# A selective-scan input stage rebuilt by quarters: convolution from PSUM, taps on TensorE, ScalarE ordered by function

## The chip, the cores and the metric

One core of one Trainium2 chip runs the whole program. The metric is the device time of one execution in microseconds (us); smaller is better. The time before is the median of three runs.

## The reference, cut to what matters

A small network runs over 64 sequences of 32 tokens (2048 tokens, 128 features): cross attention, self attention, a mixture of experts, a second cross attention, a Mamba block with a ternary feed-forward part, and a second mixture of experts. The change lies in the Mamba block, in what stands ahead of its scan:

```python
u, res = jnp.split(x @ in_proj_w.T, 2, axis=-1)          # 128 -> 2 * 256
u_c = jnp.pad(jnp.transpose(u, (0, 2, 1)), ((0, 0), (0, 0), (D_CONV - 1, 0)))
u_c = jax.lax.conv_general_dilated(u_c, conv_w[:, None, :], (1,), 'VALID',
          dimension_numbers=('NCH', 'OIH', 'NCH'), feature_group_count=D_INNER) + conv_b[None, :, None]
u = jax.nn.silu(jnp.transpose(u_c, (0, 2, 1)))           # four taps along a sequence
x_dbl = u @ x_proj_w.T                                   # 256 -> 64 + 16 + 16
dt, Bm, Cm = jnp.split(x_dbl, [DT_RANK, DT_RANK + D_STATE], axis=-1)
delta = jax.nn.softplus(dt @ dt_proj_w.T + dt_proj_b)    # 64 -> 256
A = -jnp.exp(A_log)
...                                                      # the scan, over delta, delta*u, Bm, Cm
y = y * jax.nn.silu(res)                                 # the gate
```

The feed-forward part that follows rounds its weights to three levels by their mean absolute value; that mean and the rounding are computed in the same stage.

## The kernel before

The program is a row of stages. Each stage is one block in which the five engines run lists of their own, held together by semaphores; at the end of a block all engines meet. Before the Mamba block `norm_stage` (tag `ssm_n`) adds, normalizes and transposes the tokens into `QT` (features on partitions, 2048 tokens along the row). During it SyncE issues the Mamba weights' loads (`ssm_weights`); the semaphore `s_w` counts the small ones, `s_wo` those of the output and feed-forward weights.

`ssm_in_stage` (tag `si`) prepares the scan. The 256 inner channels are two halves `h` of 128 partitions; the 2048 tokens are four quarters `q` of 512 (`Q` = 4, `NQ` = 512), which is one PSUM bank. TensorE projects 16 blocks (u of two halves, then the gate of two halves, by four quarters) through four banks (L1477). ScalarE copies u to SBUF (L1510) and takes the gate's SiLU (L1512). VectorE waits for a whole half, and convolves it with one multiplication (L1561) and three multiply-adds on shifted views (L1564), all in SBUF. ScalarE takes SiLU of each half (L1515). TensorE then forms `x_dbl` by quarters, when both halves are there (L1485), ScalarE copies it out (L1520), and VectorE splits its 32 rows for B and C into a rounded part and a rest (L1579, L1580). TensorE forms the step sizes z, by half and quarter (L1499); ScalarE copies z with its bias (L1525) and takes its absolute value (L1526), and by whole halves exp(-|z|) (L1529), a scaled copy (L1531) and ln(1 + exp) (L1533). VectorE adds a short series for small exponentials: a mask (L1594), three multiply-adds (L1597), a predicated copy (L1599); then max(z, 0) + ln (L1601). The product delta * u is made by GpSimd for half 0 (L1550) and VectorE for half 1 (L1604).

GpSimd fills the selector by one memset (L1540) and two selections (L1544), and VectorE casts it (L1571). VectorE reduces the feed-forward weights (L1575) and rounds them (L1583 to L1589). GpSimd also clears the semaphores of earlier stages, without an instruction that the busy time counts.

`ssm_scan_stage` (tag `ss`) then makes 64 steps: VectorE multiplies (L1709) and scans (L1716), ScalarE makes the decay (L1689), GpSimd multiplies by C (L1748), TensorE sums (L1666); at the end of a block VectorE adds the skip term from PSUM (L1723). It isn't edited. Next comes the block that holds `ssm_out_part`, where GpSimd first clears semaphores and then writes a constant (L1797).

Of the kernel before, what the change touches and what calls it, by code (L numbers as in the profile page):

```python
# [1413 lines left out]
def ssm_weights(nc, ctx, ins):  # L1414

    sb, ps, sem = place(nc, ctx, "ssmw")
    v = {"W": sb("in_T", [D, 2 * DI]), "WX": sb("x_T", [P, 2, RANK + 2 * NS]), "WD": sb("dt_T", [RANK, DI]),
         "cw": sb("conv_w", [P, 2, 4]), "cb": sb("conv_b", [P, 2]), "db": sb("dt_b", [P, 2]),
# [4 lines left out]
    def first(sp):  # L1423
        sp.dma_start(v["W"][:], ins["in_proj_T"]).then_inc(s_w, 16)
        sp.dma_start(v["WX"][:], ins["x_proj_T"].rearrange("(h p) n -> p h n", p=P)).then_inc(s_w, 16)
        sp.dma_start(v["WD"][:], ins["dt_proj_T"]).then_inc(s_w, 16)
        sp.dma_start(v["cw"][:], ins["conv_w"].rearrange("(h p) n -> p h n", p=P)).then_inc(s_w, 16)
        with nc.allow_non_contiguous_dma(reason="one value per partition"):
            sp.dma_start(v["cb"][:], ins["conv_b"].rearrange("(h p) -> p h", p=P)).then_inc(s_w, 16)
            sp.dma_start(v["db"][:], ins["dt_proj_b"].rearrange("(h p) -> p h", p=P)).then_inc(s_w, 16)  # L1430
# [11 lines left out]
def ssm_in_stage(nc, w, v, old):  # L1442
# [5 lines left out]
    with ExitStack() as ctx:  # L1448
        sb, ps, sem = place(nc, ctx, "si")
        W, WX, WD, cw, cb, db, s_w = (v[k] for k in ("W", "WX", "WD", "cw", "cb", "db", "s_w"))  # L1450
        XD = sb("x_dbl", [RANK + 2 * NS, T])
        pre = v["delta"]
        z = v["du"]
        neg = sb("neg_abs", [P, 2, T])
        tiny = sb("tiny", [P, 2, T])
        mask = sb("mask", [P, 2, T], mybir.dt.uint8)
        bank = ps("proj", [P, 4, NQ])
        xb = ps("x_ps", [P, 2, NQ])
        zb = ps("z_ps", [P, 2, NQ])
        s_mm, s_out, s_dve, s_conv, s_u, s_xm, s_xd, s_zm, s_z, s_neg, s_e, s_ln, s_a, s_sp = (  # L1460
            sem(n) for n in ("proj_ps", "proj", "chain", "conv", "u", "x_ps", "x_dbl", "z_ps", "z",
                               "neg_abs", "exp", "ln", "a", "softplus"))
        s_sel, s_p, s_one, s_wsum, s_wm = (sem(n) for n in ("selector", "pool", "ones", "w_abs_sum", "w_sum_ps"))
# [3 lines left out]
        ones = sb("ones", [P, P])  # L1467
        with nc.Block() as block:
            @block.tensor
            def _(pe):  # L1470
                pe.wait_ge(s_w, 128)
                for m in range(4):
                    for q in range(Q):
                        n = 4 * m + q
                        if n >= 4:
                            pe.wait_ge(s_out, n - 3)
                        pe.matmul(bank[:, q, :], W[:, m * P:(m + 1) * P], w["QT"][:, q * NQ:(q + 1) * NQ],  # L1477
                                  start=True, stop=True).then_inc(s_mm, 1)
                for q in range(Q):
                    c = slice(q * NQ, (q + 1) * NQ)  # L1480
                    pe.wait_ge(s_u, 2)
                    if q >= 2:
                        pe.wait_ge(s_xd, q - 1)
                    for h in range(2):
                        last = pe.matmul(xb[0:RANK + 2 * NS, q % 2, :], WX[:, h, :], v["u"][:, h, c], start=(h == 0),  # L1485
                                         stop=(h == 1))
                    last.then_inc(s_xm, 1)

                pe.wait_ge(s_one, 1)
                pe.wait_ge(s_wsum, 1)  # L1490
                pe.wait_ge(s_out, 16)
                pe.matmul(bank[:, 0, 0:3], ones[:], wsum[:], start=True, stop=True).then_inc(s_wm, 1)
                for h in range(2):
                    for q in range(Q):
                        n = 4 * h + q
                        pe.wait_ge(s_xd, q + 1)
                        if n >= 2:
                            pe.wait_ge(s_z, n - 1)
                        pe.matmul(zb[:, n % 2, :], WD[:, h * P:(h + 1) * P], XD[0:RANK, q * NQ:(q + 1) * NQ],  # L1499
                                  start=True, stop=True).then_inc(s_zm, 1)  # L1500

            @block.scalar
            def _(act):

                for m in range(4):
                    for q in range(Q):
                        c = slice(q * NQ, (q + 1) * NQ)
                        act.wait_ge(s_mm, 4 * m + q + 1)
                        if m < 2:
                            act.activation(pre[:, m, c], bank[:, q, :], ACT.Copy).then_inc(s_out, 1)  # L1510
                        else:
                            act.activation(v["gate"][:, m - 2, c], bank[:, q, :], ACT.Silu).then_inc(s_out, 1)  # L1512
                for h in range(2):
                    act.wait_ge(s_conv, h + 1)
                    act.activation(v["u"][:, h, :], v["u"][:, h, :], ACT.Silu).then_inc(s_u, 1)  # L1515
                act.activation(v["a"][:], v["a"][:], ACT.Exp).then_inc(s_a, 1)
                for q in range(Q):
                    c = slice(q * NQ, (q + 1) * NQ)
                    act.wait_ge(s_xm, q + 1)
                    act.activation(XD[:, c], xb[0:RANK + 2 * NS, q % 2, :], ACT.Copy).then_inc(s_xd, 1)  # L1520
                for h in range(2):
                    for q in range(Q):
                        c = slice(q * NQ, (q + 1) * NQ)
                        act.wait_ge(s_zm, 4 * h + q + 1)
                        act.activation(z[:, h, c], zb[:, q % 2, :], ACT.Identity, bias=db[:, h:h + 1])  # L1525
                        act.activation(neg[:, h, c], zb[:, q % 2, :], ACT.Abs, bias=db[:, h:h + 1]).then_inc(s_z, 1)  # L1526

                    act.wait_ge(s_z, 4 * h + 4)
                    act.activation(neg[:, h, :], neg[:, h, :], ACT.Exp, scale=-1.0).then_inc(s_e, 1)  # L1529
                    act.wait_ge(s_e, h + 1)  # L1530
                    act.activation(tiny[:, h, :], neg[:, h, :], ACT.Copy, scale=-0.25).then_inc(s_neg, 1)  # L1531

                    act.activation(v["delta"][:, h, :], neg[:, h, :], ACT.Ln, bias=1.0).then_inc(s_ln, 1)  # L1533

            @block.gpsimd
            def _(pool):

                pool.memset(ones[:], 1.0).then_inc(s_one, 1)
                sel = v["sel32"]
                pool.memset(sel[:], 0.0).then_inc(s_p, 1)  # L1540
                pool.wait_ge(s_p, 1)
                for o in (64, 96):
                    s = sel[o:o + 2 * NS]
                    last = pool.affine_select(out=s, in_=s, compare_op=ALU.not_equal, fill=1.0, base=0,  # L1544
                                              pattern=[[-1, 2 * NS], [0, P]], channel_multiplier=1)
                last.then_inc(s_sel, 1)
                clear(pool, old)

                pool.wait_ge(s_sp, 1)
                pool.tensor_tensor(v["du"][:, 0, :], v["delta"][:, 0, :], v["u"][:, 0, :], ALU.mult)  # L1550

            @block.vector
            def _(dve):
                link = chain(dve, s_dve)
                dve.wait_ge(s_w, 128)
                u3 = [v["u"][:, h, :].rearrange("p (b l) -> p b l", l=L) for h in range(2)]
                x3 = [pre[:, h, :].rearrange("p (b l) -> p b l", l=L) for h in range(2)]
# [675 lines left out]
```

## Time and profile before

| what | value |
|---|---|
| median of 3 runs | 1691.99 us (1688.39 to 1700.39) |
| profiled execution | 1693.84 us, its span 1692.0 us |
| busy share of the span | TensorE 79%, VectorE 67%, ScalarE 51%, GpSimd 50% |
| mean granted TensorE clock | 0.888 of full speed |

The span is that of one profiled execution on the core; the profiled execution's own time contains what lies around the span. Busy shares are averages over all stages, and the stages differ widely, so the stage's own stretch has to be read. In all views below times are us from the span's start; PE is TensorE, DVE VectorE, ACT ScalarE, POOL GpSimd, SP SyncE.

### The profile page before, as it was taken

Reading aid. Unit: us, or ns where it says so; the run is one execution under the profiler, and the core shown is the slowest. Engines: PE = TensorE matmul, PEld = TensorE weight load, DVE = VectorE, ACT = ScalarE, POOL = GpSimd, SP = SyncE. Lnnn points to the kernel's source line nnn. Section 1 sums busy time; section 2 is a strip of 40 time slices with the busy share of each in tenths; the row PEclk is TensorE's granted clock in tenths of the full one; section 3 lists DMA queues with packets and bytes.
Section 4 is the critical chain, followed back from the end, with each engine's and each line's share of the span. In section 5 each row is a group of like instructions: output and inputs, shape, how many; then the busy total and the mean of one; then the engine's idle time right before and its main releaser. Section 6 shows DMA issues by size and latency. Waiting matters only on the chain. (4 is left out here: it accounts for less than half of the span.)

```text
span 1692.0 us, 28348 instructions
## 1 busy us (share of the span) xinstructions
PE 1343.6 (79%) x8131; PEld 1038.2 (61%) x8134; DVE 1125.3 (67%) x2407; ACT 869.9 (51%) x2059; POOL 849.4 (50%) x968
## 2 busy tenths in 40 slices
PE   5999999574883699999999999753877784627994
PEld 4888898363662599999999999411222233324663
DVE  5777775645336476676776676578999995874444
ACT  4777776441322466666666666464545454721221
POOL 4454553322664466665665665403666663023552
PEclk8999999676996799999999999865999997557997
DMA  3222221420112100000000000100000002020113
GB/s 84 61 67 65 66 65 38 101 77 21 44 44 69 45 22 19 18 21 18 20 20 16 20 21 2 33 0 1 0 1 0 0 0 100 1 75 24 37 37 90
DMA packets 91971, 61.07 MB, mean 36 GB/s; under 512 B 13554, under 2 KB 86135, under 8 KB 91888
## 3 DMA queue, kind: packets, MB, share of 16 engines
q1 hardware_dynamic: 86320, 50.60, 10.9%
q0 software_dynamic: 4992, 9.32, 2.1%
q8 instruction: 41, 0.67, 0.2%
q14 instruction: 42, 0.34, 0.1%
q10 hardware_dynamic: 576, 0.13, 0.0%
HBM read 43.19 MB, written 17.73 MB: 36 GB/s over the span
## 5 line engine op out<-in xcount | busy, mean ns | idle before, releaser
L633 POOL TENSOR_TENSOR x_probs<-x_probs,x_recip_den 128x578 f32<-128x578 f32 (+1 forms) x192 | 213.6, 1112 | 226.2 <-DVE x_recip_den L541 226.2
L1748 POOL TENSOR_TENSOR ss_states_c<-ss_states,ss_c_rows 128x1024 f32<-128x1024 f32 x64 | 151.3, 2365 | 96.3 <-DVE ss_states L1716 86.2
L1666 PE MATMUL ss_y_ps<-ss_states_c,all_ident 128*128 128x512 f32 x256 | 137.3, 662 | 44.5 <-POOL ss_states_c L1748 35.5
L310 PE MATMUL x_probs_T_ps<-all_ident,x_probs 128*96 128x128 f32 (+2 forms) x1152 | 159.8, 275 | 11.7 <-POOL x_probs L633 4.8
L424 ACT ACTIVATE x_probs_T_hi<-x_probs_T_ps 97x768 fp32r<-97x768 f32 x128 | 103.9, 811 | 101.6 <-PE x_probs_T_ps L310 101.6
L560 DVE TENSOR_TENSOR x_probs_T_lo<-x_probs_T_ps,x_probs_T_hi 97x768 fp32r<-97x768 f32 x128 | 122.5, 957 | 48.8 <-ACT x_probs_T_hi L424 46.2
L310 PEld LDWEIGHTS x_probs_T_ps<-all_ident,x_probs 128*96 128x96 f32 (+2 forms) x1152 | 134.6, 137 | 26.8 <-issue 12.0
L1716 DVE TENSOR_TENSOR_SCAN ss_states<-ss_decay,ss_drive 128x1024 f32<-128x1024 f32 x64 | 146.0, 2282 | 0.0
L415 ACT ACTIVATE x_probs<-x_scores,x_neg_max 128x289 f32<-128x289 f32 x256 | 125.8, 500 | 4.5 <-DVE x_neg_max L534 3.0
L323 PE MATMUL x_values_ps<-x_probs_T_hi,x_ctx_rows_hi 96*128 96x256 f32 (+1 forms) x384 | 119.1, 310 | 1.2 <-DVE x_probs_T_lo L560 0.8
L275 PE MATMUL x_keys_T_ps<-all_QT,all_M 128*128 (+1 forms) x768 | 109.7, 289 | 13.0 <-PEq L735 6.6
L275 PEld LDWEIGHTS x_keys_T_ps<-all_QT,all_M 128*128 128x128 f32 x768 | 100.1, 202 | 16.1 <-issue 7.4
L1666 PEld LDWEIGHTS ss_y_ps<-ss_states_c,all_ident 128*128 128x128 f32 x256 | 46.3, 201 | 101.4 <-POOL ss_states_c L1748 53.0
L323 PE MATMUL x_values_ps<-x_probs_T_lo,x_ctx_rows_hi 96*128 96x256 f32 (+1 forms) x384 | 108.3, 282 | 0.0
L323 PE MATMUL x_values_ps<-x_probs_T_hi,x_ctx_rows_lo 96*128 96x256 f32 (+1 forms) x384 | 108.1, 281 | 0.0
L429 ACT ACTIVATE x_values_T<-x_values_ps 128x256 f32<-128x256 f32 x192 | 74.3, 387 | 58.6 <-PE x_values_ps L323 58.6
L323 PE MATMUL x_values_ps<-x_probs_T,x_ctx_rows 96*128 96x256 f32 (+1 forms) x384 | 98.4, 392 | 2.0 <-ACT all_O L434 1.4
L534 DVE TENSOR_REDUCE x_neg_max<-x_scores 128x2 f32<-128x578 f32 x128 | 94.5, 739 | 0.5 <-PE x_scores L292 0.5
L1689 ACT ACTIVATE ss_decay<-ssmi_delta,ssmw_a 128x496 f32<-128x496 f32 x128 | 81.6, 669 | 21.9 <-DVE ss_states L1716 21.9
L1709 DVE TENSOR_TENSOR ss_drive<-ssm_du,ss_b_ps 128x1024 f32<-128x1024 f32 x64 | 78.1, 1221 | 13.8 <-PE ss_b_ps L1649 8.3
L1696 ACT ACTIVATE ss_c_rows<-ss_c_ps 128x512 f32<-128x512 f32 x64 | 38.2, 596 | 92.2 <-POOL ss_states_c L1748 67.6
L292 PE MATMUL x_scores<-x_keys_T_hi,x_folded_q_hi 128*128 128x290 f32 x256 | 82.2, 321 | 0.3 <-ACT x_probs L415 0.3
(427 smaller groups left out, 3600.7 us busy)
## 6 DMA issues: line engine op xcount, KB each, us to landing
x_ctx_rows<-in_ctx SPq DMA_DIRECT2D x64, 96.0 KB
kv_a<-x_normed_rows SPq DMA_DIRECT2D x64, 96.0 KB
x_ctx_rows<-kv_a SPq DMA_DIRECT2D x64, 96.0 KB
moe1w_w_in_T<-in_moe_w_in_T SPq DMA_DIRECT2D x8, 512.0 KB, 6.9
x_ctx_rows<-in_ctx SPq DMA_DIRECT2D x64, 32.5 KB
kv_b<-x_normed_rows SPq DMA_DIRECT2D x64, 32.5 KB
x_ctx_rows<-kv_b SPq DMA_DIRECT2D x64, 32.5 KB
moe0w_w_in_T<-in_moe_w_in_T SPq DMA_DIRECT2D x8, 256.0 KB, 3.8
```

What stands on the lines that cost most here:

```text
L275: last = pe.matmul(Hp[:, h * P:(h + 1) * P], w["M"][:, 4 * n + h, :], rhs, start=True, stop=True)
L292: last = pe.matmul(S[par(j)][:, r, 0:KW], lhsT, KT[b][:, i % 2, :], start=(n == 0), stop=(n == len(PAIRS) - 1))
L310: last = pe.transpose(Tp[0:rows[c], o // 512, o % 512:o % 512 + P], Pr[:, par(j), r, cols[c]:cols[c] + rows[c]], w["ident"][:])
L323: last = pe.matmul(Zp[:, 0:256], CV[a][0:rows[c], i % (NB if first else 4), c, :], PT[b][0:rows[c], par(j), c, :], start=(c == 0 and n == ...
L415: last = act.activation(Pr[:, par(j), r, :], src[:, r, 0:KEYS], ACT.Exp, bias=NM[:, par(j), r:r + 1], accum_out=DEN[:, par(j), r:r + 1])
L424: act.activation(PT[0][:, par(j)], src, ACT.Copy).then_inc(s_pt if first else s_phi, 1)
L534: dve.tensor_reduce(NM[:, par(j), :], src[:, :, 0:KEYS], AX.X, ALU.max, negate=True).then_inc(s_max, 1)
L560: dve.tensor_tensor(PT[1][:, par(j)], src, PT[0][:, par(j)], ALU.subtract).then_inc(s_pt, 1)
L633: pool.tensor_tensor(Pr[:, par(j)], Pr[:, par(j)], RD[:, par(j), :].rearrange("p (r o) -> p r o", o=1).to_broadcast([P, 2, KEYS]), ALU.mul ...
L1666: last = pe.matmul(Yp[:, h, :], w["ident"][:], HC[:, i % 2, h, :], start=(n == 0), stop=(n == NS - 1))
L1716: dve.tensor_tensor_scan(flat(H[:, i % 2]), flat(dA[:, i % 2]), flat(dB[:, i % 2]), 0.0, ALU.mult, ALU.add).then_inc(s_h, 1)
L1748: pool.tensor_tensor(HC[:, i % 2], H[:, i % 2], both(cs[:, i % 2, :]), ALU.mult).then_inc(s_hc, 1)
```

## The change

`ssm_in_stage` is written anew by quarters.

- TensorE projects only six u blocks for VectorE: quarters 1 to 3 of both halves (`ORDER`, banks by `PROJ`). VectorE convolves them straight from PSUM into `u` (`conv`), without the bias, which ScalarE's SiLU now adds.
- The first quarter is convolved by TensorE: VectorE makes four copies of the projection weights, each scaled by a tap (`Ws`), and four products on shifted views add up in PSUM; ScalarE takes SiLU from there. For this the taps are also loaded broadcast to all partitions (512 KB).
- The bias of the step sizes becomes a 65th row of the weights against a row of ones (a one-row memset by GpSimd). ScalarE takes |z| and max(z, 0) of both halves of a quarter in one instruction each.
- The series starts from ScalarE's Square; VectorE has two multiply-adds and a mask for a quarter, then the predicated copy and an addition.
- B and C rows: ScalarE writes the rounded part, VectorE subtracts from PSUM.
- ScalarE sums the absolute feed-forward weights, preloads the SiLU table, and does its work in the order SiLU, Exp, Ln, SiLU; the gate's eight products and SiLUs go to the end.
- GpSimd multiplies delta * u for quarters 0 to 2 and VectorE for quarter 3; the clears of semaphores follow GpSimd's products. The selector is written without memset and cast. The rounded weights get a tile of their own, where before they overlaid `QT`.

```diff
+        sp.dma_start(v["cw"][:, :, :].rearrange("p o s -> p (o s)"), ins["conv_w"].rearrange("o s -> (o s)").rearrange(
+            "(o n) -> o n", o=1).to_broadcast([P, 4 * DI])).then_inc(s_w, 16)
...
             @block.tensor
+                def conv(h):
+                    pe.wait_ge(s_tap, h + 1)
+                    dst, src = seqs(ub[:, CONV[h], :]), seqs(w["QT"][:, quarter(0)])
+                    for s in range(4):
+                        last = pe.matmul(dst[:, :, s:], Ws[:, s, h * P:(h + 1) * P], src[:, :, 0:L - s],
+                                         start=(s == 0), stop=(s == 3))
...
+                project(0)
+                conv(0)
+                project(1)
+                project(2)
+                conv(1)
+                pe.wait_ge(s_one, 3)
+                pe.wait_ge(s_wsum, 3)
+                pe.matmul(zb[:, 0, 0:3], ones[:], wsum[:], start=True, stop=True).then_inc(s_wm, 1)
+                project(3)
+                x_dbl(0)
+                project(4)
+                pe.wait_ge(s_wr, 1)
+                step_sizes(0)
+                x_dbl(1)
+                project(5)
+                step_sizes(1)
+                x_dbl(2)
+                step_sizes(2)
+                x_dbl(3)
+                step_sizes(3)
+                for n in range(2 * Q):
+                    gate(n)
...
             @block.scalar
+                silu(0, 0, CONV[0])
...
+                silu(3, 1)
+                exp(0)
+                exp(1)
+                x_rows(2)
                 act.activation(v["a"][:], v["a"][:], ACT.Exp).then_inc(s_a, 1)
+                act.wait_ge(s_one, 3)
+                square(0)
+                z_parts(2)
+                x_rows(3)
+                square(1)
+                exp(2)
+                z_parts(3)
+                exp(3)
+                log(0)
+                log(1)
+                square(2)
+                log(2)
+                square(3)
+                log(3)
+                for n in range(2 * Q):
+                    act.wait_ge(s_gm, n + 1)
+                    act.activation(v["gate"][:, n // Q, quarter(n % Q)], ub[:, 1 + n % 2, :],
+                                   ACT.Silu).then_inc(s_g, 1)
...
             @block.gpsimd
+                for q in range(Q - 1):
+                    pool.wait_ge(s_sp, q + 1)
+                    pool.tensor_tensor(v["du"][:, :, quarter(q)], v["delta"][:, :, quarter(q)],
+                                       v["u"][:, :, quarter(q)], ALU.mult)
                 clear(pool, old)
...
             @block.vector
+                def conv(n):
+                    q, h = ORDER[n]
+                    dve.wait_ge(s_pm, n + 1)
+                    src, dst = seqs(ub[:, PROJ[q, h], :]), seqs(v["u"][:, h, quarter(q)])
+                    link(dve.tensor_scalar(dst, src, v["cwp"][:, h, 3:4], None, ALU.mult))
+                    for s in (1, 2):
+                        link(dve.scalar_tensor_tensor(out=dst[:, :, s:], in0=src[:, :, 0:L - s],
+                                                      scalar=v["cwp"][:, h, 3 - s:4 - s], in1=dst[:, :, s:],
+                                                      op0=ALU.mult, op1=ALU.add))
...
+                def softplus(q):
+                    delta = v["delta"][:, :, quarter(q)]
+                    dve.wait_ge(s_ln, q + 1)
+                    link(dve.copy_predicated(delta, mask[:, q % 2], tiny[:, q % 2]))
+                    dve.tensor_tensor(delta, delta, v["du"][:, :, quarter(q)], ALU.add).then_inc(s_sp, 1)
...
+                series(1)
+                softplus(0)
+                softplus(1)
+                series(2)
+                softplus(2)
+                series(3)
+                softplus(3)
+                dve.wait_ge(s_sp, Q)
+                dve.tensor_tensor(v["du"][:, :, quarter(Q - 1)], v["delta"][:, :, quarter(Q - 1)],
+                                  v["u"][:, :, quarter(Q - 1)], ALU.mult)
```

In the two new orders, ScalarE's `x_rows(q)` copies 64 rows and then 32 rows of `x_dbl` out, `z_parts(q)` takes |z| and max(z, 0), `square(q)` waits for the softplus of quarter q - 2 (`s_sp`), and TensorE's `x_dbl(q)` and `step_sizes(q)` wait for the SiLUs and for the copied rows. VectorE's `series(q)` is the two multiply-adds with the mask between them.

## Rows read from the trace of the kernel before

**Rows 1.** Timeline of the stage's first and last instructions: start, duration, engine, line

```profile
1085.09 16.70 PE L1477 MATMUL si_proj<-all_QT,ssmw_in_T 128*128 128x512 f32 x32 [0.94 <-PEq L735]
...
1162.21 2.29 DVE L1604 TENSOR_TENSOR ssm_du<-ssmi_delta,ssmi_u 128x2048 f32<-128x2048 f32 x1
1164.77 1.28 ACT L1689 ACT_TABLE_LOAD   x1 [13.73 <-PEq L1468]
```

**Rows 2.** Busy time by stretch: length, then PE, PEld, DVE, ACT, POOL, PEclk, DMA

```profile
1085.00:1114.00 29.00, 16.71 (x33) 7.08 (x33) 21.52 (x9) 14.43 (x20) 12.21 (x4) 0.74 0.00 0
1114.00:1144.00 30.00, 20.74 (x34) 7.02 (x34) 21.27 (x18) 21.86 (x28) 0.00 (x0) 0.67 0.00 0
1144.00:1165.00 21.00, 0.19 (x1) 0.23 (x2) 19.39 (x9) 7.21 (x5) 4.51 (x1) 0.50 0.00 0
1165.00:1408.00 243.00, 192.85 (x384) 70.03 (x384) 223.93 (x136) 119.73 (x193) 158.66 (x68) 0.93 0.00 0
```

**Rows 3.** Waits in the stage: who waited for whom, us, times, longest

```profile
PE si_x_ps L1485 <- ACT ssmi_u L1515: 12.2, 1, 12.2
...
DVE ssmi_u L1561 <- ACT ssmi_delta L1510: 9.3, 1, 9.3
```

**Rows 4.** VectorE's groups in the stage: busy us, mean ns

```profile
L1599 DVE COPY_PREDICATED ssmi_delta<-si_mask,si_tiny 128x2048 f32<-128x2048 uint8 x2 | 4.9, 2434 | 0.1
```

**Rows 5.** Three lines of the scan: durations in ns, least/median/most

```profile
L1709 DVE TENSOR_TENSOR ss_drive<-ssm_du,ss_b_ps x64: 1215/1221/1222, 1165.6 to 1395.7; 128x1024 f32<-128x1024 f32 x64
...
L1748 POOL TENSOR_TENSOR ss_states_c<-ss_states,ss_c_rows x64: 2337/2366/2380, 1171.3 to 1401.5; 128x1024 f32<-128x1024 f32 x64
...
L1723 DVE SCALAR_TENSOR_TENSOR ssm_du<-ssmi_u,ssmw_D,ss_y_ps x8: 723/743/748, 1232.4 to 1406.6; 128x512 f32<-128x512 f32 x8
```

**Rows 6.** VectorE beside GpSimd in the stage: line summaries (ns) and timeline

```profile
1088.86 8.61 POOL L1544 TENSOR_SCALAR_AFFINE_SELECT ssmt_sel<-ssmt_sel 32x4096 f32<-32x4096 f32 x2 [0.15 <-POOL ssmt_sel L1540]
...
L1561 DVE TENSOR_SCALAR ssmi_u<-ssmi_delta,ssmw_conv_w,ssmw_conv_b x2: 1339/1436/1534, 1092.2 to 1103.9; 128x2048 f32<-128x2048 f32 x2
...
L1564 DVE SCALAR_TENSOR_TENSOR ssmi_u<-ssmi_delta,ssmw_conv_w,ssmi_u x6: 2152/2219/5726, 1093.8 to 1109.8; 128x1984 f32<-128x1984 f32 x2, 128x1920 f32<-128x1920 f32 x2, 128x1856 f32<-128x1856 f32 x2
...
1144.94 4.51 POOL L1550 TENSOR_TENSOR ssm_du<-ssmi_delta,ssmi_u 128x2048 f32<-128x2048 f32 x1 [47.48 <-DVE ssmi_delta L1601]
...
1145.91 4.63 DVE L1594 TENSOR_SCALAR si_mask<-si_neg_abs 128x2048 uint8<-128x2048 f32 x1 [1.05 <-ACT si_neg_abs L1529]
...
L1594 DVE TENSOR_SCALAR si_mask<-si_neg_abs x2: 1228/2932/4635, 1131.2 to 1145.9; 128x2048 uint8<-128x2048 f32 x2
```

**Rows 7.** ScalarE's groups in the stage

```profile
L1510 ACT ACTIVATE ssmi_delta<-si_proj 128x512 f32<-128x512 f32 x8 | 4.8, 597 | 6.0 <-PE si_proj L1477 6.0
```

**Rows 8.** ScalarE's timeline around a table load

```profile
1131.17 1.91 ACT L1531 ACTIVATE si_tiny<-si_neg_abs 128x2048 f32<-128x2048 f32 x1
1133.10 1.28 ACT L1533 ACT_TABLE_LOAD   x1
1134.39 1.91 ACT L1533 ACTIVATE ssmi_delta<-si_neg_abs 128x2048 f32<-128x2048 f32 x1
```

**Rows 9.** Busy time by stretch, for TensorE's clock (first pair: PE busy)

```profile
1090.00:1092.00 2.00, 2.00 (x5) 0.89 (x4) 0.00 (x0) 1.07 (x2) 2.00 (x1) 0.85 0.00 0
1092.00:1102.00 10.00, 9.79 (x23) 3.99 (x21) 9.65 (x4) 7.88 (x14) 5.41 (x2) 1.00 0.00 1
...
1125.00:1128.00 3.00, 2.24 (x5) 0.59 (x4) 2.92 (x4) 2.88 (x6) 0.00 (x0) 1.00 0.00 0
1128.00:1131.00 3.00, 2.82 (x4) 1.11 (x4) 2.84 (x5) 2.97 (x4) 0.00 (x0) 0.52 0.00 0
```

**Rows 10.** The last weight load: SyncE's issue, and time to landing

```profile
1078.20 0.43 SPq L1436 DMA_DIRECT2D ssmw_ffn_w<-in_down_T  x1
...
ssmw_ffn_w<-in_down_T SPq DMA_DIRECT2D x1, 256.0 KB, 3.7
```

**Rows 11.** GpSimd's first write behind the clears of a later block

```profile
1412.53 0.10 POOL L1797 MEMSET moe_n_round<- 128x1 f32 x1 [2.73 <-issue]
```

More of the change, by code:

```diff
@@ L1470, in _, with project @@
             def _(pe):
[L1471 to L1483, printed above, removed]
+                def project(n):
+                    q, h = ORDER[n]
+                    if n == 2:
+                        pe.wait_ge(s_dc, 1)
+                    if n == 3:
+                        pe.wait_ge(s_dc, 2)
+                    if n == 4:
+                        pe.wait_ge(s_si, 4)
+                    if n == 5:
+                        pe.wait_ge(s_dc, 3)
+                    pe.matmul(ub[:, PROJ[q, h], :], W[:, h * P:(h + 1) * P], w["QT"][:, quarter(q)], start=True,
+                              stop=True).then_inc(s_pm, 1)
@@ new lines, in conv, with x_dbl @@
+                def conv(h):
[4 more added lines that the diff above has]
+                                         start=(s == 0), stop=(s == 3))
+                    last.then_inc(s_cm, 1)
+                def x_dbl(q):
+                    pe.wait_ge(s_si, (4, 4, 6, 8)[q])
+                    wait(pe, s_lo, q - 1)
@@ L1491, in _, with step_sizes @@
[L1491 to L1500, printed above, removed]
+                def step_sizes(q):
+                    pe.wait_ge(s_xd, q + 1)
+                    wait(pe, s_zr, q)
+                    for h in range(2):
+                        last = pe.matmul(zb[:, h, :], WD[:, h * P:(h + 1) * P], XD[:, quarter(q)], start=True,
+                                         stop=True)
+                    last.then_inc(s_zm, 1)
@@ new lines, in gate @@
+                def gate(n):
+                    if n == 0:
+                        pe.wait_ge(s_si, 8)
+                    wait(pe, s_g, n - 1)
+                    m = 2 + n // Q
+                    pe.matmul(ub[:, 1 + n % 2, :], W[:, m * P:(m + 1) * P], w["QT"][:, quarter(n % Q)], start=True,
+                              stop=True).then_inc(s_gm, 1)
+                pe.wait_ge(s_w, 144)
+                project(0)
+                conv(0)
+                project(1)
+                project(2)
@@ L1521, in _, with silu @@
[L1521 to L1533, printed above, removed]
+                def silu(q, h, bank=None):
+                    dst = v["u"][:, h, quarter(q)]
+                    act.activation(dst, dst if bank is None else ub[:, bank, :], ACT.Silu,
+                                   bias=cb[:, h:h + 1]).then_inc(s_si, 1)
@@ new lines, in _ @@
+                act.wait_ge(s_w, 144)
+                act.wait_ge(v["s_wo"], 64)
+                act.activation(junk[:, 0:2], cb[:], ACT.Silu).then_inc(s_a, 1)
+                act.wait_ge(s_a, 1)
+                for k in range(3):
+                    wait(act, s_wsum, k)
+                    act.activation(junk[:], raw[:, k, :], ACT.Abs, accum_out=wsum[:, k:k + 1]).then_inc(s_wsum, 1)
+                act.wait_ge(s_cm, 1)
+                silu(0, 0, CONV[0])
+                act.wait_ge(s_dc, 1)
```

197 lines of the change are left out of this document (111 added, 86 removed).

## The prediction

> **What bounds the kernel now.** One core runs a row of stages, each closed by a meeting of all engines, so a stage is worth its own length and nothing else. I read the busy time by stretch first: the stage that is rewritten lies between the last transposes of the norm and the scan. It begins with the first projection at 1085.09 and ends with VectorE's product at 1162.21, which lasts 2.29; the scan's first instruction stands at 1164.77 [rows 1]. That is 79.7 us of 1692.0, 4.7%, and all that this change can win lies there. The scan behind it keeps VectorE busy for 223.9 of 243 us and is not edited [rows 2].
>
> Inside the stage the same view shows three phases: 21.5 of 29 us of VectorE, then ScalarE and VectorE both at some 21 of 30, then VectorE alone at 19.4 of 21 [rows 2]. The waits say why nothing overlaps: VectorE waits 9.3 us for four evictions of a half before it convolves, TensorE 12.2 us for the convolutions and SiLUs of both halves [rows 3]. The chain runs on whole halves: evict, convolve, SiLU, project, step sizes, softplus. Splitting it by quarters should overlap its first two phases; the last, VectorE's softplus tail, is the one to watch.
>
> **Prices.** VectorE: 2048 elements with two SBUF inputs cost 2.29 [rows 1]; 1024 elements 1.22, and 512 with one input from PSUM 0.74 [rows 5]. The predicated copy is 2.43 for 2048 [rows 4], so I take 1.37 for 1024; the mask, 1.23 undisturbed for 2048 [rows 6], becomes 0.69. A quarter's convolution of a half is four instructions of 464 to 512 elements from PSUM: 2.8 us. ScalarE: 0.60 for 512 [rows 7] and 1.91 for 2048 [rows 8], so 1.03 for 1024; a table load 1.28 [rows 8]. TensorE: at full clock 23 passes in 9.8 us [rows 9], 0.43 a pass; a float32 product of 512 columns is two passes, 0.86, and at half clock 1.71.
>
> **Part by part, with t from 1085.1.**
> Removed: eight evictions of the projection, the split of z into an Identity and an Abs by halves, the cast of the selector on VectorE, the weights' reduction on VectorE (now three ScalarE sums under TensorE's first products), one Exp and one Ln load. Moved: eight gate SiLUs and their products from the front to the end.
>
> *Front, t 0 to 25.* TensorE: project 0 cold to 1.8, four taps of half 0, the clock rising near 5.3 as before (the stretch at 1090 to 1092 shows 0.85 [rows 9]), done 7.0; project 1 to 7.8, project 2 to 8.7, four taps of half 1 to 12.1, the weight sum, project 3 to 13.3. VectorE: eight scaled tap weights of 128 columns, not in the trace; between 0.15 (the pace of a bare fixed cost: 1.22 less 1024 elements at the rate 2.29 gives for 2048) and 0.35 each, I take 0.28, 2.2 us, hidden behind project 0 for half 0. Then convolutions at 2.3 to 5.1 and, after project 1, back to back 8.2 to 16.6. ScalarE's fourth SiLU ends at 13.1, so x_dbl 0 runs 13.3 to 15.0, step sizes 0 from 16.9 (they wait for the weight sum's reading on VectorE, queued behind four convolutions) to 18.6, x_dbl 1 to 20.3, project 5 to 21.2, VectorE's last convolution to 24.4. ScalarE is then the queue: SiLU, rows, z parts 0 (19.0 to 21.1), rows 1, SiLU, z parts 1 to 25.9, the last SiLU 26.5.
>
> *Middle, to 46.* Exp's table load 27.8, two Exps 29.9, rows 2 31.0. Rows 2 stand behind the Exps on ScalarE, and TensorE's step sizes 2 wait for them from 25.1 to 30.5. Such an idle costs the clock: in the kernel before it was full at 1125 to 1128, with TensorE busy 2.24 of 3 us, and at 0.52, the lower of its two levels, in the 3 us after it [rows 9]. Cold, step sizes 2 take to 33.9 and x_dbl 3 to 37.3; z parts 2 end 36.4, rows 3 38.8, square 1 and Exp 2 40.9, z parts 3 43, Exp 3 44.0, Ln's load 45.3, Ln 0 46.4. Warm it is 3.1 us less. VectorE's weight rounding and first series lie in its own idle here and cost nothing.
>
> *Tail.* From Ln 0 all is VectorE's: softplus of a quarter 1.37 + 1.22 = 2.6, a series 1.22 + 0.69 + 1.22 = 3.1. Left are four softplus, two series and one product: 10.4 + 6.2 + 1.2 = 17.8, to t 64.2. But GpSimd multiplies three quarters meanwhile. Two pairs of rows show what that does: the mask issued at 1145.91, under GpSimd's product of 1144.94 to 1149.45, took 4.63 instead of 1.23; of the six taps, the one issued under the selector's building took 5.73, its likes 2.15 to 2.22 [rows 6]. VectorE stood until GpSimd's instruction ended. A quarter's product on GpSimd has 2.37 [rows 5], and VectorE is never idle in the tail, so each of the three stops it for 2.3: 6.9 us more, to t 71.1. On VectorE itself they would cost 1.2 each. ScalarE's own end: square 3 waits for the second softplus (53.9), Ln 3 56.0, SiLU's load 57.3, eight gates with TensorE cold at the start, 66.7 to 69.2. Gates are hidden by VectorE while the stops hold; without the stops, the gates become the end at 62 to 67. The semaphore clears now follow GpSimd's last product: clears of the next such place took 2.73 [rows 11], and VectorE has over 5 us left then. Nothing.
>
> With 0.3 for the meeting the stage is 71.4 long against 79.7: 8.3 us less.
> *Two rules against the rows.* The first step of a half's convolution took 1.34 to 1.53 from SBUF [rows 6]; from PSUM it takes four times 0.74, 1.4 to 1.6 us more over a half, less than the 3.5 us by which the stopped tap was longer. The taps from PSUM have one SBUF input, as the scan's 1.22 has, which stays at 1.22 beside GpSimd's 2.37 [rows 5]: I stretch none of them. The Trainium skill, "VectorE: DVE Perf Modes", section "Rules for kernel authors", speaks against the change: it would copy a matmul's output from PSUM to SBUF first where many operations follow on it.
>
> Of table loads, the Trainium skill, "ScalarE: Activation LUTs", section "What ACT_TABLE_LOAD costs", gives some 2.66 us with a drain, by which the two loads on the path would add 2.8 us. The rows show the load at 1133.10, right behind the end at 1133.08, and the next activation at 1134.39 [rows 8]: no room for a drain, and 1.28 is what I use.
>
> *Loads.* One more transfer (0.5 us of SyncE's issue, 512 KB broadcast) stands ahead of the weights. The last of them was issued at 1078.20 and took 3.7 [rows 10], 3.2 us before the stage. At the end of the range it is late by 1; I take 0.
>
> *Below and above.* Unseen are Relu and Abs in SiLU's table and Square in Ln's. The range is 0 to 8 loads of 1.28, 0 to 10 us; Abs and Identity after Ln needed none, nor did Copy anywhere, so I take 0. The scan may begin with a warmer TensorE: 0 to -1, I take 0. Profiled execution: 1693.84 - 8.3 = 1685.5; it lies 1.8 above the median of 1692.0, so the time predicted is 1684.
>
> **Rivals.**
> 1. *No stops* (GpSimd's products slip in without holding VectorE): tail 64.2, gates 62 to 67, stage 64.5 to 67; with the warm middle 61.5. Against it: both pairs in rows 6. For it: GpSimd asks while VectorE holds, and its turn may fall in VectorE's waits. 1692 - 13 to - 18: 1674 to 1679. Chance 0.2.
> 2. *The clock is lost early.* TensorE's gaps at 15.9 and 21.2 resemble what it had before 1128 [rows 9]. Step sizes 0, x_dbl 1 and project 5 then run cold, 4.3 us more, of which some 3.5 reach ScalarE's queue: 1687 to 1688. Chance 0.2.
> 3. *Slower: TensorE cold through the whole stage.* 38 products instead of 32, 1.71 each: the front's order gives project 5 at 34.3, z parts 1 at 40.3, Ln 0 at 62.4, the end at 87: 1692 + 8 = 1700. It turns slower where more than about 8 us of TensorE's work on the path runs cold beyond what I have. Against it: before, products back to back ran at 1.00 [rows 9]. Chance 0.06, with table loads by function (the same price) in it.
> 4. *The split buys nothing*, since ScalarE's queue, not VectorE, orders the front, with small waits of 0.3 at each of some twenty handovers: +5, 1689. Chance 0.12.
> My forecast has the rest, 0.42.
>
> **How the numbers follow.** About 1% (17 us) is what a measurement of this kernel can tell from no change. A gain of 17 needs a stage under 63: only the warm end of rival 1, with what I may have priced too high, 0.13. Slower by 17 takes more than rival 3 gives, 0.02. The range runs from the upper half of rival 1 to rival 4 with a margin for the loads, 1674 to 1694; outside are the warmest case and rival 3.
>
> **What the profile after should show.** Scan's first instruction near 1156.5. Convolutions of 2.8 with none stretched while the selector is built. First Ln at 1085 + 43 to 46. In the tail one VectorE instruction in each of three stretches at 3 to 3.6 us where 1.2 is its own time. TensorE idle near 1110 to 1115 and at half clock after it. Gates ending before VectorE. I am wrong if the tail has no stretched instruction, if a table load stands before Relu or Square, or if VectorE waits in the tail.

## The result and the profile after

The changed kernel took 1681.35 us (median of 13 runs, 1674.36 to 1687.84) against 1691.99 for the kernel before (13 runs, 1687.7 to 1700.39). The ratio is 0.9936 with a 95% interval of 0.992 to 0.9951: 0.6% faster, 8 to 13.5 us. The prediction was 1684 in a range of 1674 to 1694.

The profiled execution took 1686.9 us, its span 1685.2. The stage's marks on TensorE and ScalarE, from the timeline (start, duration, engine, line):

```profile
1091.00 2.05 PE L1502 MATMUL si_u_ps<-all_QT,ssmw_in_T 128*128 128x512 f32 x2 [0.94 <-PEq L735]
...
1091.02 1.28 ACT L1605 ACT_TABLE_LOAD   x1 [0.33 <-PEq L735]
1115.89 1.28 ACT L1589 ACT_TABLE_LOAD   x1
1134.32 1.28 ACT L1600 ACT_TABLE_LOAD   x1
1146.01 1.28 ACT L1650 ACT_TABLE_LOAD   x1
1160.55 1.28 ACT L1832 ACT_TABLE_LOAD   x1 [4.34 <-PEq L1488]
```

The five loads cut the stage by function: SiLU, Exp, Ln, SiLU for the gates, and Exp of the scan. From 1091.0 to 1160.55 it is 69.5 us; before it was 79.7 [rows 1]. So 10.2 us come from the stage, where 8.3 were forecast. The rest of the two spans differs by +5.9 ahead of the stage (it begins at 1091.0 instead of 1085.1) and by -2.6 behind it (527.2 and 524.6 us from the scan's start to the end). Nobody edited those stages; only the Mamba weights' loads, issued during the norm, are now one large transfer more. In later profiles of kernels with the same code ahead of it the stage begins anywhere from 1082.0 to 1091.0. That is why stages are compared below, and medians only beside them.

The same view by stretch, for the three parts (length, PE, PEld, DVE, ACT, POOL, PEclk), answers to [rows 2]:

```profile
1091.00:1116.00 25.00, 22.80 (x50) 9.30 (x50) 21.86 (x38) 15.36 (x25) 9.87 (x6) 0.94 0.00 0
1116.00:1134.30 18.30, 13.90 (x16) 4.83 (x16) 10.27 (x13) 13.61 (x16) 0.00 (x0) 0.56 0.00 0
1134.30:1160.60 26.30, 8.13 (x14) 2.83 (x13) 23.20 (x15) 13.48 (x17) 9.75 (x3) 0.69 0.00 0
```

The front is full on TensorE and VectorE, the middle on nobody, and the tail is VectorE's, 23.2 of 26.3 us. Over the whole stage VectorE is busy for 55.3 us where it was 62.1, and idle for 14.2 where it was 17.6. So some two thirds of the gain, 6.7 us, are work that VectorE no longer has (among it the selector's cast of 2.3, the weights' reduction of 1.8 and one of three multiply-adds of the series, against 2.5 for the new tap weights), and 3.4 are better overlap. No run separates the split into quarters from the rest of the rewriting.

*The front.* Under the selector's building, VectorE's convolution steps (timeline; a row with x2 holds two instructions) keep their own length, 0.70 to 0.75:

```profile
1093.48 7.73 POOL L1663 TENSOR_SCALAR_AFFINE_SELECT ssmi_sel<-si_nil 32x4096 fp32r<-32x4096 f32 x2 [0.15 <-POOL si_x_dbl L1660]
...
1094.19 1.49 DVE L1684 SCALAR_TENSOR_TENSOR ssmi_u<-si_u_ps,ssmw_conv_taps,ssmi_u 128x496 f32<-128x496 f32 x2
1095.71 0.70 DVE L1687 SCALAR_TENSOR_TENSOR ssmi_u<-si_u_ps,ssmw_conv_taps,ssmi_u 128x464 f32<-128x464 f32 x1
```

*The middle.* TensorE's timeline, then its clock by stretch:

```profile
1113.13 1.88 PE L1519 MATMUL si_x_ps<-ssmi_u,ssmw_x_T 128*96 128x512 f32 x4
1119.72 3.78 PE L1528 MATMUL si_z_ps<-si_x_dbl,ssmw_dt_T 65*128 65x512 f32 x4 [4.71 <-ACT si_x_dbl L1576]
1123.30 3.62 PE L1519 MATMUL si_x_ps<-ssmi_u,ssmw_x_T 128*96 128x512 f32 x4
```

```profile
1091.00:1093.00 2.00, 2.00 (x3) 0.92 (x4) 2.00 (x7) 1.94 (x3) 1.89 (x4) 0.50 0.00 0
...
1119.70:1131.00 11.30, 10.60 (x12) 3.82 (x13) 6.22 (x8) 7.06 (x9) 0.00 (x0) 0.50 0.00 0
```

After 4.71 us of idle the same kind of product costs 3.62 instead of 1.88, at the lower level (0.50).

*The tail.* Rows of GpSimd and VectorE from the first Ln on:

```profile
1139.48 3.23 POOL L1669 TENSOR_TENSOR ssm_du<-ssmi_delta,ssmi_u 128x1024 f32<-128x1024 f32 x1 [38.28 <-DVE ssmi_delta L1710]
1143.88 3.26 POOL L1669 TENSOR_TENSOR ssm_du<-ssmi_delta,ssmi_u 128x1024 f32<-128x1024 f32 x1 [1.16 <-DVE ssmi_delta L1710]
1151.50 3.26 POOL L1669 TENSOR_TENSOR ssm_du<-ssmi_delta,ssmi_u 128x1024 f32<-128x1024 f32 x1 [4.36 <-DVE ssmi_delta L1710]
...
1138.10 1.23 DVE L1710 TENSOR_TENSOR ssmi_delta<-ssmi_delta,ssm_du 128x1024 f32<-128x1024 f32 x1
1139.24 1.30 DVE L1709 COPY_PREDICATED ssmi_delta<-si_mask,si_tiny 128x1024 f32<-128x1024 uint8 x1
1140.58 3.22 DVE L1710 TENSOR_TENSOR ssmi_delta<-ssmi_delta,ssm_du 128x1024 f32<-128x1024 f32 x1
...
1144.97 2.72 DVE L1701 TENSOR_SCALAR si_mask<-si_neg_abs 128x1024 uint8<-128x1024 f32 x1
...
1152.59 2.72 DVE L1701 TENSOR_SCALAR si_mask<-si_neg_abs 128x1024 uint8<-128x1024 f32 x1
...
1159.06 1.22 DVE L1746 TENSOR_TENSOR ssm_du<-ssmi_delta,ssmi_u 128x1024 f32<-128x1024 f32 x1
```

GpSimd asks at 1139.48 and stands behind the predicated copy, which ends at 1140.54; then it runs its 2.2 us, and VectorE's addition of 1.23 takes 3.22. The mask of 0.69 takes 2.72 twice, at 1144.97 and 1152.59. Each of the three products costs VectorE 2.0 us. The mask has only one input, `si_neg_abs` in SBUF, and is stopped as the addition with its two is.

### The profile page after: what moved, and what is told of

Same layout as the page of the kernel before. It is cut to its first block and busy times, and to the rows that moved or that the text cites. A ratio compares the mean times of both kernels' runs of the same rounds, so it can differ in the third digit from the quotient of the medians.

```text
span 1685.2 us, 28423 instructions
## 1 busy us (share of the span) xinstructions
PE 1352.9 (80%) x8143; PEld 1044.7 (62%) x8146; DVE 1119.1 (66%) x2439; ACT 869.0 (52%) x2065; POOL 853.1 (51%) x972
```

## The experiments

The kernels, with the marks of their own profiles. Front: to Exp's load; middle: to Ln's load; tail: to the scan's first instruction. Ratios are to the kernel before on the same chip, with 95% intervals. Of the edits of the changed kernel only e8 has an interval wholly below that of the changed kernel; for the others the evidence is the profile.

| kernel | front | middle | tail | stage | median us | ratio |
|---|---|---|---|---|---|---|
| before | | | | 79.7 | 1691.99 | 1 |
| changed | 24.9 | 18.4 | 26.2 | 69.5 | 1681.35 | 0.9936 (0.992 to 0.9951) |
| changed, again | 23.8 | 16.6 | 26.3 | 66.7 | 1683.05 | 0.9944 (0.9926 to 0.9962) |
| e1 products on VectorE | 24.9 | 18.4 | 23.5 | 66.8 | 1678.75 | 0.9919 (0.9895 to 0.9942) |
| e2 products left out | 25.4 | 17.8 | 21.0 | 64.1 | 1678.28 | 0.992 (0.9889 to 0.995) |
| e3 rows first | 24.9 | 12.5 | 26.2 | 63.7 | 1677.56 | 0.9912 (0.9887 to 0.9938) |
| e4 gates in the gap | 26.2 | 13.9 | 26.3 | 66.3 | 1678.75 | 0.9932 (0.9908 to 0.9957) |
| e5 series ahead | 27.6 | 19.7 | 20.7 | 68.0 | 1678.13 | 0.9907 (0.9877 to 0.9938) |
| e6 convolve from SBUF | 32.1 | 17.0 | 26.2 | 75.3 | 1688.3 | 0.9967 (0.9945 to 0.999) |
| e7 taps on VectorE | 27.2 | 16.6 | 26.3 | 70.1 | 1683.35 | 0.9951 (0.9935 to 0.9968) |
| e8 three findings | 26.0 | 14.9 | 18.0 | 58.9 | 1673.0 | 0.988 (0.9855 to 0.9904) |
| e9 e8 and fills | 26.5 | 14.9 | 18.0 | 59.4 | 1675.9 | 0.9895 (0.9868 to 0.9923) |
| e11 before, one product moved | | | | 79.9 | 1691.05 | 0.9989 (0.9966 to 1.0012) |

**The stops (e1, e2).** The edits:

```diff
-                for q in range(Q - 1):
-                    pool.wait_ge(s_sp, q + 1)
-                    pool.tensor_tensor(v["du"][:, :, quarter(q)], v["delta"][:, :, quarter(q)],
-                                       v["u"][:, :, quarter(q)], ALU.mult)
```

That alone is e2. In e1 VectorE's last product becomes a loop over all four quarters.

> VectorE makes all four products of delta and u at the end of its list, GpSimd none; nothing else changes. In the changed kernel the stage (from TensorE's first projection to the scan's first instruction) is 69.5 us and three VectorE instructions of the tail take 3.22, 2.72 and 2.72 us where 1.23 and 0.69 are their own. Theory (GpSimd's products stop VectorE for 2.0 us each): the three stretched ones fall to 1.23, 0.69 and 0.69, three products of 1.22 come on top, the stage is 2.3 us shorter, 67.2. Rival (the stretching has another cause, such as ScalarE's writes): they stay stretched and the stage is 3.7 us longer.

> GpSimd's three products are left out and not made anywhere, so the drive of quarters 0 to 2 is wrong; it measures the stops alone. Theory: the stage is 6.0 us shorter, 63.5, with no VectorE instruction of the tail over 1.35 us; the gates on ScalarE may then be the end, which would leave 5.5 of it. Rival (VectorE isn't what the scan waits for in the tail, ScalarE's gates are): under 2 us.

Measured: tails of 23.5 and 21.0 against 26.2, so 2.8 and 5.3 us less before rounding, and stages of 66.8 and 64.1 (67.2 and 63.5 expected). In e2 ScalarE ends last:

```profile
1146.92 1.23 DVE L1742 TENSOR_TENSOR ssm_du<-ssmi_delta,ssmi_u 128x1024 f32<-128x1024 f32 x1
...
1148.32 0.60 ACT L1650 ACTIVATE ssmi_gate<-si_u_ps 128x512 f32<-128x512 f32 x1 [0.36 <-PE si_u_ps L1538]
```

From Ln's load (at 1128.22 here) to the start of VectorE's last product it is 18.7 us against 24.7 in the changed kernel, 6.0 less: 2.0 for each of the three. The last gate ends at 1148.92, 0.8 behind VectorE, and hides that much of the gain. In e1 the stretched addition and mask, and the last four products together, on VectorE's timeline:

```profile
1136.04 1.22 DVE L1706 TENSOR_TENSOR ssmi_delta<-ssmi_delta,ssm_du 128x1024 f32<-128x1024 f32 x1
...
1138.43 0.69 DVE L1697 TENSOR_SCALAR si_mask<-si_neg_abs 128x1024 uint8<-128x1024 f32 x1
...
1148.36 4.62 DVE L1743 TENSOR_TENSOR ssm_du<-ssmi_delta,ssmi_u 128x1024 f32<-128x1024 f32 x4
```

Both are back at their own length with nothing changed ahead of them but GpSimd's silence. The stops are shown, and so is that a product handed to GpSimd costs VectorE 2.0 us where it would spend 1.15 on it. The Trainium skill, "SBUF — State Buffer", section "Who interferes with whom", has the rule: a GpSimd instruction that reads SBUF and a VectorE instruction with two SBUF inputs exclude each other for a whole instruction, and so does one of a single input, such as `tensor_scalar`, when it runs in a mode that uses both of VectorE's ports. The trace agrees that both kinds are stopped, the addition (two inputs) and the mask (a `tensor_scalar`, 0.69 us for 1024 elements where the addition takes 1.23), and in both directions: GpSimd's 3.23 at 1139.48 holds 1.06 of waiting.

**TensorE's gap (e3, e4).**

```diff
+                x_rows(2)
                 exp(0)
                 exp(1)
-                x_rows(2)
```

```diff
                 x_dbl(2)
+                gate(0)
+                gate(1)
                 step_sizes(2)
```

> On ScalarE the copies of the rows of quarter 2 go ahead of the two Exps instead of behind them. In the changed kernel TensorE idles 4.7 us there and runs the next four products at half clock. Theory (the order of ScalarE's list starves TensorE, and the idle costs it its clock): the idle is 1.5 us, step sizes 2 take 1.98 instead of 3.78, Ln starts 4.5 us earlier, the stage is 65.0. If only the order counts and the clock is lost anyway: 2.9 us, 66.6. Rival (VectorE's tail fixes the end whatever ScalarE does): 0.

> TensorE makes the first two gate products in the gap ahead of step sizes 2, ScalarE's list is unchanged. Theory (the half clock behind the gap comes from the idle): with the gap half filled step sizes 2 and x_dbl 3 run at 1.98 and 1.88 instead of 3.78 and 3.62, Ln starts 3 to 3.5 us earlier, stage near 66. Rival (what is left of the idle is enough to lose the clock): the gates' products are done by 1119.7 at any clock, and the stage stays at 69.5, or 1.7 longer if they run over.

Measured: 5.9 and 3.2 us less than the changed kernel's first profile, 3.0 and 0.4 less than its second. The middle shows more than the sum: 18.4 and 16.6 in the two profiles of the changed kernel, 13.9 with two gates' products laid in the gap, although ScalarE's list is the same. TensorE of e4, timeline and clock:

```profile
1109.80 1.98 PE L1538 MATMUL si_u_ps<-all_QT,ssmw_in_T 128*128 128x512 f32 x4 [0.92 <-ACT ssmi_u L1572]
1113.60 1.98 PE L1528 MATMUL si_z_ps<-si_x_dbl,ssmw_dt_T 65*128 65x512 f32 x4 [1.81 <-ACT si_x_dbl L1578]
1115.42 1.88 PE L1519 MATMUL si_x_ps<-ssmi_u,ssmw_x_T 128*96 128x512 f32 x4
```

```profile
1109.80:1120.00 10.20, 7.61 (x16) 2.68 (x16) 7.44 (x11) 9.92 (x13) 0.00 (x0) 1.00 0.00 0
```

Step sizes 2 run at 1.98 where they took 3.78, and the clock stays full, as it does in e9, which fills the gap too. In all five profiles with the gap of 4.71 (the changed kernel's two, e1, e2, e5) the two groups behind it ran at the lower level, wholly or in part. So filling the gap keeps the clock. The rival, that a shorter idle loses it too, did not come true in e4, but it did in e3, which its expectation did not foresee:

```profile
1111.75 1.98 PE L1528 MATMUL si_z_ps<-si_x_dbl,ssmw_dt_T 65*128 65x512 f32 x4 [1.39 <-ACT si_x_dbl L1576]
1113.57 3.48 PE L1519 MATMUL si_x_ps<-ssmi_u,ssmw_x_T 128*96 128x512 f32 x4
```

Behind an idle of 1.39 us step sizes 2 still run at 1.98, but x_dbl 3 takes 3.48 (granted clock 0.52 from 1113.6 to 1117.0), and e8 does the same (3.49). e4 kept its clock over idles of 0.92 and 1.81. So the length of the idle alone does not say whether the clock is lost; what does stays open. e3 gains all the same, because ScalarE has no idle left between Exp's and Ln's load, where in the changed kernel it waited 4.6 us for TensorE (1.97, 1.48 and 1.14). Its middle of 12.5 has its 1.2 us of copies in the front, so its gain there is part transfer. Its clock began full, so its twin is the second profile of the changed kernel, against which its stage is 3.0 us shorter; against the first it is 5.9, and 4.5 was expected.

**The tail's length (e5).** Four buffers for the series' tile and the mask instead of two, and both lists reordered:

```diff
                 exp(2)
+                square(2)
                 z_parts(3)
                 exp(3)
+                square(3)
                 log(0)
                 log(1)
-                square(2)
                 log(2)
-                square(3)
                 log(3)
```

> The series' tile and the mask get four buffers instead of two, so that Square of quarters 2 and 3 on ScalarE and both series on VectorE go ahead of Ln. GpSimd's products stay. Theory (the tail is VectorE's list from the first Ln on): two series of 3.1 us leave it, ScalarE's Square ahead of Ln costs 1.1; four softplus of 2.5, the stops of 2.0 and one product remain, the stage is 4 us shorter than 69.5, 65.5. Rival (the gates on ScalarE and TensorE, 8 to 9 us behind the last Ln, take over the end): under 2 us.

Measured: the stage is only 1.6 shorter than 69.5. From Exp's load on it is 40.4 against 44.7, the 4.3 expected; the front took 27.6 instead of 24.9, with code that e5 does not touch. TensorE's clock by stretch shows how:

```profile
1101.00:1103.00 2.00, 1.86 (x5) 0.88 (x6) 1.90 (x5) 0.72 (x1) 0.00 (x0) 1.00 0.00 0
1103.00:1106.00 3.00, 3.00 (x6) 1.05 (x5) 1.78 (x3) 1.94 (x2) 0.00 (x0) 0.56 0.00 0
```

It rose later at the start and was lost once more in the front, right behind step sizes 0, which had waited 1.2 us. The two can be told apart: in e4 the clock rose as late and was not lost, and the front is 26.2, so the late rise costs 1.3 us over 24.9 and the loss 1.4. The loss behind the same idle of 1.2 us came in e2 and e9 too (x_dbl 1 took 3.33 and 3.53 instead of 1.88), and in the six other profiles with the same front it did not.

**How much the clock moves one kernel (the changed kernel again).**

> The changed kernel itself, once more, on the chip of the next two runs. In eight profiles so far the front (from TensorE's first product to Exp's load) is 24.9 to 27.6 us with one code, and the granted clock in its first 4 us is 0.50 in some and 1.00 in others. If the front moves with what TensorE's clock happens to be, this profile shows another split of the clock with a stage between 67 and 72.3; if the spread comes from the edits of the experiments, it shows 24.9 and 69.5 again. Time near 1681.

Measured: front 23.8, stage 66.7, time 1683.05. Its first two microseconds, to be read against the 0.50 of the changed kernel's first profile:

```profile
1082.50:1084.50 2.00, 1.75 (x4) 0.68 (x5) 2.00 (x7) 1.96 (x3) 1.89 (x4) 1.00 0.00 0
```

One code gives stages of 69.5 and 66.7. So one profile's stage is good to some 3 us where TensorE orders it, and single parts must be compared between profiles whose clock agrees.

**Convolving from SBUF (e6).** ScalarE copies each u block to the tile that delta will use, and VectorE waits for the copy:

```diff
+                def copy_u(n):
+                    q, h = ORDER[n]
+                    act.wait_ge(s_pm, n + 1)
+                    act.activation(v["delta"][:, h, quarter(q)], ub[:, PROJ[q, h], :], ACT.Copy).then_inc(s_cp, 1)
...
-                    dve.wait_ge(s_pm, n + 1)
-                    src, dst = seqs(ub[:, PROJ[q, h], :]), seqs(v["u"][:, h, quarter(q)])
+                    dve.wait_ge(s_cp, n + 1)
+                    src, dst = seqs(v["delta"][:, h, quarter(q)]), seqs(v["u"][:, h, quarter(q)])
```

> The six u blocks are first copied to SBUF by ScalarE (0.6 us each) and VectorE convolves from there, while GpSimd builds the selector at t 2.5 to 10.2. Theory (two SBUF inputs exclude GpSimd's reading instruction): multiply-adds issued under the selector take up to 4 us and more instead of 0.7, the fourth SiLU and the first x_dbl come 2.5 us later, two copies on ScalarE cost 1.2, the stage is 3.7 us longer, 73.2. Rival (the rule of the Trainium skill, page VectorE: DVE Perf Modes, section Rules for kernel authors: copy from PSUM to SBUF first where many operations follow): no multiply-add over 0.8 us, each convolution 0.4 shorter, the stage 0 to 1 us shorter.

Measured: 75.3, 5.8 us longer than the changed kernel's first profile, where 3.7 was expected; its median of 1688.3 is above the changed kernel's too, though the intervals of the ratios meet. The front alone is 7.2 longer, of which some 1.3 is the clock's, which rose as late as in e4 (front 26.2); the middle gives 1.4 back. GpSimd and VectorE in its timeline:

```profile
1089.55 7.80 POOL L1676 TENSOR_SCALAR_AFFINE_SELECT ssmi_sel<-si_nil 32x4096 fp32r<-32x4096 f32 x2 [0.15 <-POOL si_x_dbl L1673]
...
1090.62 3.04 DVE L1695 TENSOR_SCALAR ssmi_u<-ssmi_delta,ssmw_conv_taps 128x512 f32<-128x512 f32 x1 [1.06 <-ACT ssmi_delta L1571]
1093.70 4.93 DVE L1697 SCALAR_TENSOR_TENSOR ssmi_u<-ssmi_delta,ssmw_conv_taps,ssmi_u 128x496 f32<-128x496 f32 x2
...
1099.28 0.48 DVE L1695 TENSOR_SCALAR ssmi_u<-ssmi_delta,ssmw_conv_taps 128x512 f32<-128x512 f32 x1
```

A first step of 0.48 took 3.04, and two of 0.75 took 4.93. The expectation had foreseen only the multiply-adds; the first step, with one SBUF input, is stopped as the mask is. The copy does shorten a step once GpSimd is done, 0.48 instead of 0.75, but only one in four; here it is 0.27 a convolution against 6 us of stops and six copies on ScalarE. The Trainium skill, "VectorE: DVE Perf Modes", section "Rules for kernel authors", would copy first where many operations follow. With four operations and GpSimd reading SBUF beside them, this run goes against it: 75.3 against 69.5.

**The taps on TensorE undone (e7).** Eight projections, eight convolutions on VectorE in order of the quarters, no scaled weights (the broadcast load stays).

```diff
-        ORDER = [(1, 0), (1, 1), (2, 0), (2, 1), (3, 0), (3, 1)]
+        ORDER = [(q, h) for q in range(4) for h in range(2)]
+        PROJ = {qh: n % 4 for n, qh in enumerate(ORDER)}
```

> TensorE's taps and VectorE's tap weights are undone: VectorE convolves all eight blocks from PSUM, in order of the quarters, and TensorE projects eight. The rest is as in the changed kernel. Theory (VectorE's last convolution sets when ScalarE may turn to Exp): eight convolutions of 2.95 from t 2.1 end at 27.2 instead of 23.4, Exp's load comes 3.1 us later and the stage is 72.6. Rival (ScalarE's queue orders the front and the taps on TensorE buy nothing): 69.5, give or take 0.7.

Measured: 70.1, which lies in the rival's range (69.5, give or take 0.7). But e7's clock began full, so its twin is the second profile of the changed kernel: fronts of 27.2 and 23.8, middles of 16.6 in both, tails of 26.3 in both, 3.4 us for the taps, as the theory had it. Its last convolution ends 26.4 us into the stage, the 27.2 expected less the cold start that it did not have. The medians, 1683.35 against 1681.35 and 1683.05, don't settle it; the pairing by clock was made afterwards, so I call the taps' worth likely, not shown.

**One part alone in the kernel before (e11).** GpSimd's product goes to VectorE's end.

```diff
-                pool.wait_ge(s_sp, 1)
-                pool.tensor_tensor(v["du"][:, 0, :], v["delta"][:, 0, :], v["u"][:, 0, :], ALU.mult)
...
+                dve.tensor_tensor(v["du"][:, 0, :], v["delta"][:, 0, :], v["u"][:, 0, :], ALU.mult)
                 dve.tensor_tensor(v["du"][:, 1, :], v["delta"][:, 1, :], v["u"][:, 1, :], ALU.mult)
```

> The kernel before, with GpSimd's product of half 0 moved to VectorE's end and nothing else. Theory of the stops: the mask of half 1 falls from 4.63 to 1.23 us, the product adds 2.29, and the stage is 1.1 shorter than 79.7. Rival: the mask stays long and the stage is 2.3 longer.

Measured: 79.9, no gain. The mask is as expected (4.63 before [rows 6]):

```profile
1152.31 1.23 DVE L1591 TENSOR_SCALAR si_mask<-si_neg_abs 128x2048 uint8<-128x2048 f32 x1 [1.06 <-ACT si_neg_abs L1529]
1154.25 6.94 DVE L1594 SCALAR_TENSOR_TENSOR si_tiny<-si_tiny,si_neg_abs 128x2048 f32<-128x2048 f32 x3 [0.71 <-ACT si_tiny L1531]
```

but the step behind it now waits 0.71 for ScalarE. 2.6 of the 3.4 us come back and 2.2 go to the product, so the stage is 0.4 shorter from the mask on; ahead of it this profile is 0.6 longer, with TensorE's x_dbl products at 9.60 us against 9.03, a difference of the clock. The 1.1 us expected did not come. A stop costs its length only as far as the next step had its inputs.

**The findings together (e8, e9).** e8 has e1, e3 and e5, and four banks for the gates.

> Three findings together: VectorE makes all four products; the rows of quarter 2 go ahead of the Exps; four buffers with both late series ahead of Ln. Besides, the gates use four banks instead of two. If the three add up: Ln's load at t 39.6, Ln 0 done at 42, four softplus to 52, four products to 57, the stage near 57.3, 12 us under the changed kernel's 69.5 and 22 under the 79.7 of before; the time near 1669. Rival (gates take over the end): with TensorE at half clock they end near t 55 and cost nothing; if their products start only behind ScalarE's SiLU one by one, 60.

> As the kernel with the three findings together (stage 58.9), with one gate product ahead of step sizes 2 and two ahead of step sizes 3 on TensorE. Theory (ScalarE's list has no idle left between Exp's and Ln's load there, 14.9 us of which its work fills all but 0.2): TensorE keeps its clock and nothing is gained, the stage stays within 0.7 of 58.9 but for the clock of the front. Rival (TensorE's clock is worth its 3 us here too): 56.

Measured: e8 58.9 (57.3 expected; 1.3 of the miss lies ahead of Ln's load, at t 40.9 instead of 39.6), 1673.0 us (1669 expected), 0.988 of before with an interval that ends at 0.9904, below the changed kernel's 0.992: it beats both. Its marks and VectorE's last products:

```profile
1083.09 1.28 ACT L1604 ACT_TABLE_LOAD   x1 [0.33 <-PEq L735]
1109.07 1.28 ACT L1589 ACT_TABLE_LOAD   x1
1123.98 1.28 ACT L1599 ACT_TABLE_LOAD   x1
1129.19 1.28 ACT L1649 ACT_TABLE_LOAD   x1
1141.98 1.28 ACT L1828 ACT_TABLE_LOAD   x1 [5.06 <-PEq L1488]
...
1137.10 4.62 DVE L1742 TENSOR_TENSOR ssm_du<-ssmi_delta,ssmi_u 128x1024 f32<-128x1024 f32 x4
```

e9 has 59.4, within the 0.7 expected. The middle is 14.9 in both, while e9's TensorE holds its clock there and e8's doesn't (0.97 and 0.77): ScalarE's list fills it (14.8 of 15.0 us busy), and TensorE's clock is worth nothing behind a full list.

## Why the prediction was right, and where a term was off

- *The stage's length.* 71.4 forecast, 69.5 and 66.7 measured. Against the sum the first profile is 1.6 shorter in the front, 0.9 longer in the middle and 1.2 shorter in the tail, 0.9 of it the stops.
- *What the gain is.* The prediction looked for it in overlapping the first two phases. The trace gives overlap 3.4 us of the gain and less work on VectorE 6.7; the prediction lists the removed work too, but gives neither a share.
- *The clock at the start.* This is the largest mis-sized term. I took the rise at t 5.3 from the kernel before; it came near t 3 in the first profile and at once in the second. Exp's load stood at 24.9 and 23.8 instead of 26.5. Where the rise did come that late, in e4, Exp's load stood at 26.2, so the rest of the front was priced well.
- *VectorE's prices.* Convolution 2.94 (0.75 + 1.49 + 0.70) for 2.8, tap weights 2.49 for 2.2, predicated copy 1.30 for 1.37, series and additions to the hundredth. Neither stretched nor stopped in the front, as said.
- *The gap and the half clock behind it.* 4.7 us of idle (5.4 forecast), then 3.78 and 3.62: as said, and e4 shows that filling the gap saves the clock. Ln's load stood at 43.3 for 44.0, but only because the front was short: the middle itself took 18.4 for 17.5. The sum had no wait of ScalarE for step sizes 3, which came at half clock and held it up for 1.14 us.
- *The tail and the stops.* The stops are 2.0 us each, not 2.3 (GpSimd's own time without waiting is 2.2), so 6.0 for 6.9; e2 measured it alone. Two of the three hit the mask, whose own time is 0.69, and so show 2.72 where I said 3 to 3.6. The rest of the tail took 17.5 for 17.8.
- *Gates hidden.* They ended 4.1 us ahead of VectorE.
- *Loads and tables.* No load stands before Abs, Relu or Square; the last weight load landed 2.9 us ahead of the stage.
- *Rivals.* The first (no stops) fell in e1 and e2. The second (clock lost early) did not happen in the changed kernel's profiles, but in three of nine with the same front (e2, e5, e9); in e5 it cost 1.4 where I had 3.5. The third never came near; the clock in the front was 0.94. The fourth, small waits summed to 5, was not there: the stage was shorter than its sum.
- *From stage to time.* The profiled execution came out at 1686.9 for 1685.5, but by luck: the stage gave 1.9 more than forecast, and stages that nobody edited took 3.3 more on balance. The median moved by 10.6, the stage by 10.2 to 13.0.

## What to carry to other kernels

Before handing work to GpSimd, look at what VectorE runs meanwhile: with everything in SBUF on both sides, a product of 1.15 us on VectorE cost it 2.0 on GpSimd, and the mask, with a single input, was stopped as the addition was; the convolution's steps, with an input in PSUM, were not. Give TensorE something to do in a gap if the products behind it are waited for, and leave it alone if another engine's list is full anyway. Where one engine ends a stage, move out of its tail whatever needs only early inputs, even at the price of more buffers (4.3 us here, from Exp's load on).

## What the runs showed that I had not expected

TensorE's clock at a stage's start was 0.50 in some profiles and 1.00 in others of the same code (0.50 at 1091.0 in the changed kernel's first profile, 1.00 at 1082.5 in its second), and it fell behind short idles in some and not in others (0.56 at 1103 to 1106 in e5, TensorE busy 1.86 of the 2 us before, and idle for 1.2 ahead of that; the same idle left it at 1.00 in both profiles of the changed kernel). One kernel's stage so moved by 2.8 us (69.5 and 66.7), as much as the effects of e1, e4 or e7.
